# One scatter at a time in every third half step, and delta's first half two half steps later: a layer of a state-space block and routed experts on one core

## The chip, the cores and the metric

The kernel runs on one core of a Trainium2 chip. The metric is the time of one execution on the device in microseconds (us). The kernel before takes 786.18 us (the median of 3 runs, 785.83 to 788.18).

## What is computed

The input x holds 4 sequences of 1024 tokens with 128 features (4096 tokens in all). Two sublayers stand one behind the other, each with a layernorm, a scale and a shift from a condition vector in front and a gate behind it:

```python
h = layernorm(x) * (1 + ca) + sa
u = sigmoid(causal_conv(h @ W1 + b1));  gate = sigmoid(h @ W2 + b2)   # 256 channels
xp = u @ x_proj_w                                # 64 + 16 (B) + 16 (C) columns
delta = softplus(xp[:, :64] @ dt_proj_w + dt_proj_b)
s[d, n] = exp(delta[d] * A[d, n]) * s[d, n] + delta[d] * B[n] * u[d]  # along time, 16 states
y[d] = sum_n s[d, n] * C[n] + u[d] * D[d]
x = x + ga * ((y * gate) @ Wo + bo)
h = layernorm(x) * (1 + cb) + sb
x = x + gb * experts(h)                          # 2 of 8 experts per token, inner size 352
```

All numbers are float32.

## The kernel before

**Segments and steps.** The 4096 tokens are cut into 8 segments of 512 (two per sequence). A segment has features on the partitions, in two halves a = 0 and 1 of 128 channels. The scan over time goes through 128 steps k: segment s = k // 16 and state n = k % 16. A step has two half steps, one for each half. The code calls a half step of a segment a gap: gap = 2n + a, 0 to 31. The 16 steps of one segment are window s. Windows -2 and -1 come ahead of the scan (the prologue) and have no steps.

**One step, engine by engine.** POOL (line 536) and ACT (line 980) scale S = (delta u) B[n], token rows on partitions, in four pieces (`scale_in`, two steps ahead). PE turns S into PSUM by transposes (`turn_in`, line 715, one step ahead). ACT makes dA = exp(delta A) (line 988). DVE scans each half (line 1278) into a slot of `ring`. POOL multiplies the two scanned halves with C[n] (line 556). PE adds the product to y in PSUM by transposes that accumulate (`add_state`, line 724, three steps later). In the even windows POOL also keeps the last state (line 552). Each engine has its own written-out order of work; semaphores hold it where it needs another's result. DVE's scans of half step g come ahead of its other work of half step g. PE's turn of step k + 1 stands in step k and waits until a PSUM bank is free, that is, for an earlier scan.

**The other work, hung into the half steps.** Each engine has a `gap_work(gap, window)`, called in each half step, that does pieces of other segments: `front` (layernorm, the two input products, the convolution as four taps, gate) for segment window + 2 from half step 10 on, else window + 1; `project` (xp, delta, B, delta times u) for segment window + 1; `tail` (output product, second layernorm, router) for segment window - 1 or - 2; and the routing for segment window - 2. POOL's `gap_work` of both half steps of a step comes behind that step's product (lines 546 to 560).

**delta, in `project`.** DVE makes delta of the first half in half steps 19 and 20 and of the second in 22 and 23 (`softplus`, lines 1085 to 1097). PE transposes the halves into the PSUM bank FB (line 656), once both halves of delta are there, because the bank holds intermediates of the softplus until then (line 655). DVE multiplies each transposed half by u (line 1074, the product at 1082) and so writes duT, from which S of the next segment is scaled. The half transposed second waits for the product of the first, as both use FB. ACT and POOL wait for the second product before the first scaling of a segment (lines 534 and 977).

**The scatters, in POOL's `gap_work`.** For the segment window - 2 the router has chosen 2 experts per token and DVE the rows (`positions`, half step 8). From half step 9 on POOL writes the token rows to the table in HBM by indirect DMAs of 128 rows of 136 floats (`scatter`, line 464): 4 chunks of 128 tokens times 2 choices, 8 in all. `scatter_ready` (line 471) writes the tokens' places and waits for the rows. Windows 2 to 7 have them for segments 0 to 5; those of segments 6 and 7 are issued later between the experts' tiles (line 563). In half step 19 POOL also refines the second layernorm's factors (line 497).

**The hand-over.** SP waits for every scatter of the first three sequences (lines 398 and 399), then loads the experts' token tiles one by one (line 402). PE, when the last three products have been added, turns the first tile (line 860), and then works through the 78 tiles with what is left of the tail and the routing beside them (`tile_schedule`, line 301).

The order of the pieces on POOL in one step:

```python
if k + 2 < STEPS:
    scale_in(k + 2)
pool.wait_ge(scanned, (k + 1) * HALVES)
...
nc.gpsimd.tensor_tensor(ring[:, k % RING], ring[:, k % RING],
                        Cb[:, group_ % 2, own, :].unsqueeze(1).to_broadcast([P, HALVES, BANK]),
                        ALU.mult).then_inc(prod_ready, 1)
gap_work(2 * n, s)
gap_work(2 * n + 1, s)
```

Of the kernel before, what the change touches and what calls it, by code (L numbers as in the profile page):

```python
# [15 lines left out]
EXPERTS, INTER, TOPK = 8, 352, 2  # L16
# [46 lines left out]
def act_scaled(k):  # L63

    return sum(CS - pool_chunks(j) for j in range(k + 1))


def pool_scaled(k):
    return sum(pool_chunks(j) > 0 for j in range(k + 1))


def adaln_kernel(nc, xT_d, w1_d, w2_d, wo_d, xproj_d, dtw_d, alog_d, conv_d, cols_d, bo_d, router_d,
# [6 lines left out]
    with ctx:  # L79
# [204 lines left out]
        def places(gap, window):  # L284


            front = window + 2 if gap >= FRONT else window + 1
            inner_ = window + 1
            tail_ = window - 1 if gap >= TAIL_GAP - 1 else window - 2
            return tuple(f if 0 <= f < SEGS else None for f in (front, inner_, tail_))  # L290
# [3 lines left out]
        def routed(window):  # L294

            return window - 2 if 0 <= window - 2 < SEGS else None

        def group_of(f):
            return int(f >= SHARED_SEGS)
# [140 lines left out]
        def _(pool):  # L440
# [23 lines left out]
            def scatter(f, c, j):  # L464

                g = f % SEG
                nc.gpsimd.indirect_dma_start(token_rows[group_of(f)],  # L467
                                             bass.IndirectOffsetOnAxis(ap=pos[:, j, g * CS + c:g * CS + c + 1], axis=0),
                                             h2r[:, j, g * CS + c, :], None).then_inc(written[g], 16)

            def scatter_ready(f):


                b, g = divmod(f, SEG)
                cut_ = slice(g * CS, (g + 1) * CS)
                wait(pool, written[g], writes(b))
                pool.wait_ge(read["rows"], f + 1)
                nc.gpsimd.tensor_scalar(h2r[:, :, cut_, HID], place_f[:, :, cut_], float(b * SEQ), None, ALU.add
                                        ).then_inc(places_ready, 1)
                pool.wait_ge(table_cleared, 16 * (CLEARS if group_of(f) else SHARED_CLEARS))  # L480
                pool.wait_ge(read["prefix"], f + 1)
                pool.wait_ge(places_ready, f + 1)

            def refine(v, rs, seeded, steps, base, done):

                seeded()
                nc.gpsimd.tensor_scalar(rs[1], v, LN_EPS, None, ALU.add).then_inc(steps, 1)
                pool.wait_ge(steps, base + 1)
                nc.gpsimd.tensor_tensor(rs[1], rs[1], rs[0], ALU.mult).then_inc(steps, 1)
                pool.wait_ge(steps, base + 2)  # L490
                nc.gpsimd.tensor_tensor(rs[1], rs[1], rs[0], ALU.mult).then_inc(steps, 1)
                pool.wait_ge(steps, base + 3)
                nc.gpsimd.tensor_scalar(rs[1], rs[1], -0.5, 1.5, ALU.mult, ALU.add).then_inc(steps, 1)
                pool.wait_ge(steps, base + 4)
                nc.gpsimd.tensor_tensor(rs[2], rs[1], rs[0], ALU.mult).then_inc(done, 1)

            def tail_refine(f):
                refine(tstat[:, :, 1], [trs[:, i, :] for i in (1, 2, 3)], lambda: pool.wait_ge(tseed, f + 1),
                       tstep, 4 * f, trs_ready)

            def add_bias(b):
                pool.wait_ge(stat_filled, SEG * (b + 1))
                nc.gpsimd.tensor_scalar(xT[:, b * SEQ:(b + 1) * SEQ], xT[:, b * SEQ:(b + 1) * SEQ], gabo[:, b:b + 1], None,  # L503
                                        ALU.add).then_inc(gabo_added, 1)

            def gap_work(gap, window):
                _, _, tail_ = places(gap, window)
                if window == -1 and gap == 5:
                    add_bias(0)
                if window == -1 and gap in (13, 14, 15):  # L510
                    add_bias(gap - 12)
                if window == -1 and gap == 19:
                    refine(fstat[:, FIRST:, 1], [frs[:, i, FIRST:] for i in (1, 2, 3)], lambda: pool.wait_ge(fseed[1], 1),
                           fstep[1], 0, fstep[1])
                    pool.wait_ge(fstep[1], 5)
                    nc.gpsimd.tensor_tensor(frs[:, 4, FIRST:], fstat[:, FIRST:, 0], frs[:, 3, FIRST:], ALU.mult).then_inc(fstep[1], 1)
                    pool.wait_ge(fstep[1], 6)
                    nc.gpsimd.tensor_scalar(frs[:, 4, FIRST:], frs[:, 4, FIRST:], -1.0, None, ALU.mult).then_inc(frs_ready[1], 1)
                if tail_ is not None and gap == 19:
                    tail_refine(tail_)  # L520
                f = routed(window)
                if f is not None and gap in (9, 14, 20, 26):
                    if gap == 9:
                        scatter_ready(f)
                    for j in range(TOPK):
                        scatter(f, (9, 14, 20, 26).index(gap), j)

            def scale_in(k):
                s, n = divmod(k, NSTATE)
# [11 lines left out]
            for window in (-2, -1):  # L541
                for gap in range(GAPS):
                    gap_work(gap, window)
# [35 lines left out]
        def _(pe):  # L579
            def product(out, lhsT, rhs, start=True, stop=True):  # L580
                return nc.tensor.matmul(out, lhsT, rhs, start=start, stop=stop)  # L581

            def turn(out, block_in, start=True, first=0):
                at = slice(first, first + block_in.shape[0])
                return nc.tensor.matmul(out, block_in, ident[at, at],  # L585
                                        is_transpose=True, start=start, stop=True, skip_group_check=True)
# [3 lines left out]
            def fill(name, where, count, work):  # L590
                if last_read[where]:
                    pe.wait_ge(*last_read[where])
                work(BANKS[where]).then_inc(filled[name], 1)
                last_read[where] = (read[name], count)

            def turns(name, where, count, area):

                def work(out):
                    for c in range(CS):
                        last = turn(out[:, c * P:(c + 1) * P], area[:, c * P:(c + 1) * P])  # L600
                    return last
                fill(name, where, count, work)
# [40 lines left out]
            def project(gap, f):  # L643
                if gap in (3, 6):
                    a = (gap - 3) // 3
                    fill(f"dt{a}", "FB", f + 1,
                         lambda out: product(out, dtw[:, a * P:(a + 1) * P], xp[0:DTRANK, :]))
                if gap == 9:
                    def work(out):
                        for c in range(CS):  # L650
                            last = turn(out[:, c * NSTATE:(c + 1) * NSTATE], xp[DTRANK:DTRANK + NSTATE, c * P:(c + 1) * P],
                                        first=DTRANK)
                        return last
                    fill("bt", "FB", f + 1, work)
                    last_read["FB"] = (delta_ready, HALVES * (f + 1))
                if gap in (22, 26):
                    a = (gap - 22) // 4
                    turns(f"dT{a}", "FB", f + 1, delta[:, f % 2, a, :])

            def tail(gap, f):  # L660
# [395 lines left out]
        def _(dve):  # L1056
# [15 lines left out]
            def project(gap, f):  # L1072
                if gap in (19, 20, 22, 23):
                    softplus((gap - 19) // 3, (gap - 19) % 3, f)
                if gap in (24, 27):
                    a = (gap - 24) // 3
                    dve.wait_ge(filled[f"dT{a}"], f + 1)
                    dve.wait_ge(read[f"uT{a}"], f + 1)
                    if f > 1:
                        dve.wait_ge(scaled_act, act_scaled((f - 1) * NSTATE - 1))  # L1080
                        dve.wait_ge(scaled_pool, pool_scaled((f - 1) * NSTATE - 1))
                    V.tensor_tensor(duT[:, f % 2, :, a * P:(a + 1) * P], uT[:, :, a * P:(a + 1) * P],  # L1082
                                    FB.rearrange("p (c d) -> p c d", c=CS), ALU.mult).then_inc(read[f"dT{a}"], 1)
# [383 lines left out]
```

## Time and profile before

| | |
|---|---|
| median of 3 runs | 786.18 us |
| the profiled execution | 785.38 us, of which its span 783.6 |
| mean granted clock of TensorE, as a share of 2.4 GHz | 0.936 |
| busy, of the span: PE, DVE, ACT, POOL | 83%, 72%, 70%, 70% |
| prologue, windows 0 to 7, experts | up to 64 us, 64 to 568, from then on |

Window starts, by DVE's first scan, are at 64, 124, 184, 249, 314, 379, 445 and 506 us. PE, DVE, ACT and POOL are TensorE, VectorE, ScalarE and GpSimd. PEld is the loading of weights. A row that ends in `<-` names what ended an engine's idle time, with the line of the releasing instruction. "issue" is idle time for which the profile shows no wait. Times are us from the start of the span unless a row says otherwise.

### The profile page before, as it was taken

Reading aid. Unit: us, or ns where it says so; the run is one execution under the profiler, and the core shown is the slowest. Engines: PE = TensorE matmul, PEld = TensorE weight load, DVE = VectorE, ACT = ScalarE, POOL = GpSimd, SP = SyncE. Lnnn points to the kernel's source line nnn. Section 1 sums busy time; section 2 is a strip of 40 time slices with the busy share of each in tenths; the row PEclk is TensorE's granted clock in tenths of the full one; section 3 lists DMA queues with packets and bytes.
Section 4 is the critical chain, followed back from the end, with each engine's and each line's share of the span. In section 5 each row is a group of like instructions: output and inputs, shape, how many; then the busy total and the mean of one; then the engine's idle time right before and its main releaser. Section 6 shows DMA issues by size and latency. Waiting matters only on the chain.

```text
span 783.6 us, 14888 instructions
## 1 busy us (share of the span) xinstructions
PE 648.4 (83%) x4536; PEld 544.9 (70%) x4536; DVE 567.7 (72%) x1181; ACT 552.3 (70%) x1030; POOL 551.6 (70%) x534
## 2 busy tenths in 40 slices
PE   3868879969879888978987987687678999999991
PEld 3334757857757667766775766676667999999991
DVE  5066679889797988968979788898744565555775
ACT  3258969969887986986988698687526655666540
POOL 2056969978899888889979889988915555544440
PEclk9999989989999999999999999989879999999996
DMA  6050777886622951221111221161001222224433
GB/s 211 17 150 2 192 178 172 209 211 160 231 68 82 288 165 69 90 97 68 63 62 69 94 84 62 69 182 68 17 25 54 60 77 74 75 72 131 141 99 128
DMA packets 76205, 85.50 MB, mean 109 GB/s; under 512 B 6848, under 2 KB 67072, under 8 KB 72032
## 3 DMA queue, kind: packets, MB, share of 16 engines
q1 hardware_dynamic: 70432, 72.87, 32.4%
q0 software_dynamic: 4544, 9.58, 3.6%
q10 hardware_dynamic: 1152, 2.10, 0.7%
q8 instruction: 39, 0.64, 0.4%
q14 instruction: 38, 0.31, 0.1%
HBM read 52.68 MB, written 31.84 MB: 108 GB/s over the span
## 4 chain that ended last, share of the span: by engine, by line
PE 42%; POOL 20%; ACT 13%; DVE 12%; issue 10%; DMA 2%; SPq 1%; ACTq 0%; POOLq 0%; DVEq 0%
PE psum L581 26%; PE psum L585 15%; POOL ring L556 13%; DVE ring L1278 4%; ACT S L980 4%; ACT dA L988 4%; POOL S L536 3%; POOL token_rows L467 3%; DVE xn L1062 1%; DVE psum L1091 1%; DVE delta L1097 1%; SPq L415 1%; PE psum L740 1%; POOL state L552 1%; ACT L921 1%
## 5 line engine op out<-in xcount | busy, mean ns | idle before, releaser
L556 POOL TENSOR_TENSOR ring<-ring,Cb 128x1024 f32<-128x1024 f32 x128 | 302.6, 2366 | 29.4 <-DVE ring L1278 24.2
L585 PEld LDWEIGHTS psum<-ident,S 128*128 128x128 f32 x1024 | 126.8, 148 | 121.9 <-issue 82.3
L585 PE MATMUL psum<-ident,S 128*128 128x128 f32 x1024 | 165.8, 288 | 52.4 <-POOL S L536 17.7
L980 ACT ACTIVATE S<-duT,BT 128x256 f32<-128x256 f32 x376 | 163.6, 502 | 55.4 <-PE psum L585 30.4
L988 ACT ACTIVATE dA<-delta,A 128x512 f32<-128x512 f32 x256 | 178.6, 716 | 6.8 <-DVE ring L1278 6.7
L585 PE MATMUL psum<-ident,ring 128*128 128x128 f32 x1056 | 162.9, 285 | 16.0 <-DVE ring L1421 13.2
L1278 DVE TENSOR_TENSOR_SCAN ring<-dA,state,psum 128x512 f32<-128x512 f32 x128 | 158.9, 1268 | 17.9 <-PE psum L585 17.5
L1278 DVE TENSOR_TENSOR_SCAN ring<-dA,psum 128x512 f32<-128x512 f32 x128 | 151.4, 1209 | 22.8 <-PE psum L585 14.4
L585 PEld LDWEIGHTS psum<-ident,ring 128*128 128x128 f32 x1056 | 131.1, 148 | 17.5 <-issue 14.3
L573 POOL DMA_INDIRECT results<-xn,result_at x78 | 75.4, 967 | 96.1 <-DVE xn L1401 88.0
L581 PE MATMUL psum<-uT,S 128*128 128x128 f32 x936 | 119.8, 279 | 0.5 <-issue 0.5
L581 PEld LDWEIGHTS psum<-uT,S 128*128 128x128 f32 x936 | 113.4, 196 | 1.3 <-issue 1.3
L1032 ACT COPY S<-gateup_w 128x736 f32 x78 | 62.7, 805 | 56.7 <-PE psum L581 55.8
L1406 DVE TENSOR_TENSOR S<-S,psum 128x384 f32<-128x384 f32 x78 | 43.2, 554 | 61.2 <-ACT S L1042 55.4
L536 POOL TENSOR_TENSOR S<-duT,BT 128x256 f32<-128x256 f32 x120 | 80.7, 673 | 8.8 <-DVE duT L1082 8.4
L467 POOL DMA_INDIRECT token_rows<-h2r,pos x64 | 63.7, 995 | 21.1 <-issue 14.3
L581 PE MATMUL psum<-hT,w1c 128*128 128x512 f32 x128 | 69.9, 645 | 3.6 <-ACT hT L868 2.8
L581 PE MATMUL psum<-soft,S 128*128 (+1 forms) x468 | 65.3, 276 | 1.9 <-DVE S L1406 1.9
L581 PEld LDWEIGHTS psum<-soft,S 128*128 128x128 f32 (+1 forms) x468 | 58.6, 192 | 2.5 <-issue 2.5
L1042 ACT ACTIVATE S<-psum 128x384 f32<-128x384 f32 x78 | 38.2, 490 | 26.2 <-PE psum L581 25.4
L503 POOL TENSOR_SCALAR xT<-xT,gabo 128x1024 f32<-128x1024 f32 x4 | 11.4, 2870 | 35.4 <-PE psum L585 26.6
L585 PE MATMUL psum<-ident,delta 128*128 128x128 f32 x64 | 13.6, 352 | 26.6 <-DVE delta L1097 26.6
(203 smaller groups left out, 781.3 us busy)
## 6 DMA issues: line engine op xcount, KB each, us to landing
Cb<-c_rows SPq DMA_DIRECT2D x32, 1024.0 KB, 4.8
token_rows<-zeros SPq DMA_DIRECT2D x34, 544.0 KB, 9.2
uT<-token_rows SPq DMA_DIRECT2D x78, 68.0 KB
ring<-results SPq DMA_DIRECT2D x16, 256.0 KB, 4.7
xT<-in_xT SPq DMA_DIRECT2D x4, 512.0 KB, 5.0
out_T<-xT ACTq DMA_DIRECT2D x8, 256.0 KB, 2.0
stage<-in_xT SPq DMA_DIRECT2D x6, 256.0 KB, 6.7
gateup_w<-in_gate SPq DMA_DIRECT2D x1, 1408.0 KB, 8.3
```

Source lines behind the costliest of these rows:

```text
L467: nc.gpsimd.indirect_dma_start(token_rows[group_of(f)], bass.IndirectOffsetOnAxis(ap=pos[:, j, g * CS + c:g * CS + c + 1], axis=0), h2r[:, ...
L536: nc.gpsimd.tensor_tensor(S[:, k % S_SLOTS, CS - own:, :], duT[:, s % 2, CS - own:, :], BT[:, s % 2, CS - own:, n:n + 1].to_broadcast([P, ...
L556: nc.gpsimd.tensor_tensor(ring[:, k % RING], ring[:, k % RING], Cb[:, group_ % 2, own, :].unsqueeze(1).to_broadcast([P, HALVES, BANK]), AL ...
L573: nc.gpsimd.indirect_dma_start(results, bass.IndirectOffsetOnAxis(ap=result_at[:, t % (2 * XS_SLOTS):t % (2 * XS_SLOTS) + 1], axis=0), ob[ ...
L581: return nc.tensor.matmul(out, lhsT, rhs, start=start, stop=stop)
L585: return nc.tensor.matmul(out, block_in, ident[at, at], is_transpose=True, start=start, stop=True, skip_group_check=True)
L980: nc.scalar.activation(S[:, k % S_SLOTS, c, :], duT[:, s % 2, c, :], ACT.Identity, scale=BT[:, s % 2, c, n:n + 1]).then_inc(scaled_act, 1)
L988: nc.scalar.activation(dA[:, (k * HALVES + a) % DA_SLOTS, :], delta[:, s % 2, a, :], ACT.Exp, scale=A[:, a, n:n + 1]).then_inc(da_ready, 1)
L1032: nc.scalar.copy(both_w[:, par % 2, :], gateup_w[:, ds(e * 2 * INTER, INTER + NIN * P)]).then_inc(weights_copied, 1)
L1042: nc.scalar.activation(silu[:, par % 2, :], PG(par)[:, 0:NIN * P], ACT.Silu).then_inc(silu_ready, 1)
L1278: V.tensor_tensor_scan(ring[:, k % RING, a, :], dA[:, (k * HALVES + a) % DA_SLOTS, :], db(k, a), state[:, n, a:a + 1] if s % SEG else 0.0, ...
L1406: V.tensor_tensor(innerT[:, par % 2, :], silu[:, par % 2, :], PU(par)[:, 0:NIN * P], ALU.mult).then_inc(inner_ready, 1)
```

## The change

In POOL's `gap_work` the 8 scatters of a segment, in pairs in half steps 9, 14, 20 and 26, are issued one by one in half steps 9, 12, 15, 18, 21, 24, 27 and 30, in the same order. On PE the transposes of delta's first half stand in half step 24 and not in 22; those of the second half stay in 26. On DVE delta times u of the first half stands in half step 25 and not in 24; that of the second stays in 27. Nothing else differs.

```diff
                 f = routed(window)
-                if f is not None and gap in (9, 14, 20, 26):
+                if f is not None and 9 <= gap and gap % 3 == 0:
                     if gap == 9:
                         scatter_ready(f)
-                    for j in range(TOPK):
-                        scatter(f, (9, 14, 20, 26).index(gap), j)
+                    scatter(f, (gap - 9) // 3 // TOPK, (gap - 9) // 3 % TOPK)
...
-                if gap in (22, 26):
-                    a = (gap - 22) // 4
+                if gap in (24, 26):
+                    a = (gap - 24) // 2
                     turns(f"dT{a}", "FB", f + 1, delta[:, f % 2, a, :])
...
-                if gap in (24, 27):
-                    a = (gap - 24) // 3
+                if gap in (25, 27):
+                    a = (gap - 25) // 2
                     dve.wait_ge(filled[f"dT{a}"], f + 1)
```

## Rows read from the trace of the kernel before

**Rows 1.** Stretch of window 5: PE, PEld, DVE, ACT, POOL busy; clock, DMA, GB/s.

```profile
379.00:445.00 66.00, 56.92 (x369) 44.87 (x368) 54.80 (x84) 53.83 (x107) 56.30 (x48) 0.92 0.21 74
```

**Rows 2.** Waits, whole span: us in total, times, longest.

```profile
PE psum L585 <- DVE delta L1097: 26.6, 8, 5.0
```

**Rows 3.** Timeline of PE in window 5: start, us, what, idle before.

```profile
403.64 1.08 PE L585 MATMUL psum<-ident,S 128*128 128x128 f32 x4 [2.65 <-issue]
...
423.62 0.63 PE L585 MATMUL psum<-ident,S 128*128 128x128 f32 x4 [0.95 <-ACT S L980]
...
428.05 1.11 PE L585 MATMUL psum<-ident,delta 128*128 128x128 f32 x4 [3.37 <-DVE delta L1097]
...
430.66 1.92 PE L581 MATMUL psum<-hT,w1c 128*128 128x512 f32 x2
```

**Rows 4.** Timeline of DVE in window 5.

```profile
433.63 1.28 DVE L1278 TENSOR_TENSOR_SCAN ring<-dA,state,psum 128x512 f32<-128x512 f32 x1 [2.30 <-PE psum L585]
...
438.58 0.69 DVE L1082 TENSOR_TENSOR duT<-uT,psum 128x512 f32<-128x512 f32 x1 [1.32 <-PE psum L585]
```

**Rows 5.** Timeline of POOL in window 5.

```profile
400.56 1.07 POOL L467 DMA_INDIRECT token_rows<-h2r,pos  x1 [0.81 <-POOL h2r L478]
...
402.92 0.62 POOL L536 TENSOR_TENSOR S<-duT,BT 128x256 f32<-128x256 f32 x1
...
410.85 2.37 POOL L556 TENSOR_TENSOR ring<-ring,Cb 128x1024 f32<-128x1024 f32 x1 [1.54 <-DVE ring L1278]
...
437.34 2.36 POOL L556 TENSOR_TENSOR ring<-ring,Cb 128x1024 f32<-128x1024 f32 x1 [2.62 <-DVE ring L1278]
```

**Rows 6.** Timeline of POOL in windows 0 and 1, products 13 and 14.

```profile
116.61 0.19 POOL L552 COPY state<-ring 128x2 f32<-128x2 f32 x1 [1.26 <-DVE ring L1278]
...
120.98 0.19 POOL L552 COPY state<-ring 128x2 f32<-128x2 f32 x1 [1.18 <-DVE ring L1278]
...
175.65 2.36 POOL L556 TENSOR_TENSOR ring<-ring,Cb 128x1024 f32<-128x1024 f32 x1 [1.47 <-DVE ring L1278]
...
180.02 2.36 POOL L556 TENSOR_TENSOR ring<-ring,Cb 128x1024 f32<-128x1024 f32 x1 [1.45 <-DVE ring L1278]
```

**Rows 7.** Waits of POOL, a stretch for each of windows 2 to 7.

```profile
POOL state L552 <- DVE ring L1278: 3.4, 4, 1.2
...
POOL ring L556 <- DVE ring L1278: 5.2, 5, 1.7
...
POOL state L552 <- DVE ring L1278: 2.7, 4, 1.2
...
POOL ring L556 <- DVE ring L1278: 6.5, 5, 2.6
...
POOL state L552 <- DVE ring L1278: 1.6, 3, 0.8
...
POOL ring L556 <- DVE ring L1278: 5.1, 4, 2.3
```

**Rows 8.** Timeline of PE in the prologue.

```profile
55.53 1.11 PE L585 MATMUL psum<-ident,delta 128*128 128x128 f32 x4 [4.99 <-DVE delta L1097]
...
56.44 3.79 PE L581 MATMUL psum<-hT,w1c 128*128 128x512 f32 x6
```

**Rows 9.** Timeline at the scan's end; landing of its last two scatters; DMA issues.

```profile
565.40 0.96 POOL L467 DMA_INDIRECT token_rows<-h2r,pos  x1 [0.30 <-issue]
...
566.38 4.67 POOL L556 TENSOR_TENSOR ring<-ring,Cb 128x1024 f32<-128x1024 f32 x2
...
569.56 5.60 SPq L407 DMA_DIRECT2D uT<-token_rows  x5
...
572.87 0.42 PE L585 MATMUL psum<-ident,uT 128*128 128x128 f32 x1
...
DMA to landing us min/median/max: 3.0/3.2/3.4
...
cT<-in_cT SPq DMA_DIRECT2D x1, 2.0 KB, 1.7
```

## The prediction, made from the rows above
> **What bounds the kernel now.** I read the table by stretches first. In window 5, which stands for the six windows that scatter, POOL is busy 56.30 of 66 us, DVE 54.80, ACT 53.83, and PE's 56.92 are stretched by a clock of 0.92 [rows 1]. No engine is full: the window is set by waits that pass round the ring DVE, PE, POOL. So I then read who waits for whom. The one PE wait that the change names is that for delta, 26.6 us in 8 waits, one per segment [rows 2]. I followed it through window 5 engine by engine.
>
> First place, the transposes of delta. PE comes to half step 22 and waits 3.37 us for the delta that DVE makes in half step 23, and then transposes it at the half clock: four transposes last 1.11 us, and the next tap (two matmuls) 1.92 [rows 3]. PE is normally a step ahead of DVE; this wait takes the lead away, so DVE's scans now wait for PE: 2.30 us before the third of them, and 1.32 before the second half's product [rows 4]. POOL's product 13 waits 2.62 us for its scan [rows 5].
>
> Second place, the pair of scatters behind product 4. From the first scatter at 400.56 until S is scaled again at 402.92, POOL does nothing for PE [rows 5]. PE stands idle 2.65 us (the row says issue; the S that it turns was scaled until 403.54) and comes back at the half clock, 1.08 us for four transposes [rows 3]; DVE's scans come late behind it, and POOL's product 7 waits 1.54 us for one [rows 5].
>
> When both places are relieved POOL is next: its own instructions and their issue gaps fill all of a window but the waits for scans, 1.6 to 6.5 us in windows 2 to 7 [rows 7]. The gain can't be larger than those waits, however early PE and DVE come.
>
> **The change, part by part.** Read from the diff, only the first half moves by much: its transposes from half step 22 to 24, its product with u from 24 to 25. The second half stays at 26 and 27.
>
> On PE the first half is moved past a turn of S, a state addition and a tap of half step 23, then a turn and an addition of 24, and the tail's transposes of hn. All need only what is there, and PE does them in the time in which it waits now. The bank FB is held until half step 27 as before. On DVE the product moves behind one scan, so scan 25 comes 0.69 us earlier [rows 4]. Nobody but the second transposes waits for it: ACT and POOL wait for the second product alone. A new wait can be seen: PE reaches the first transposes behind the turn of step 13, which needs POOL's scaling behind the scatter of step 10. That is 1 scatter there in place of 2.
>
> Prologue (window -1). PE waits 4.99 us for delta; one tap of three that fill 3.79 us moves into that wait [rows 8], so both halves and the first scans come 3.79/3 = 1.3 us earlier.
>
> Windows 0 and 1 scatter nothing, and POOL waits at products 12, 13 and 14. Product 12 comes 0.69 earlier; the waits at 13 and 14 go, because two scans with a product of u between them (2 x 1.28 + 0.69 = 3.25 us) last hardly longer than POOL's own step (180.02 less 175.65 less the wait, 2.9). Window 0: 0.69 + 1.26 + 1.18 = 3.1. Window 1: 0.69 + 1.47 + 1.45 = 3.6 [rows 4, 6].
>
> Windows 2 to 7. In window 5 the wait of 2.62 goes with the delta wait. The wait of 1.54 goes because one scatter less stands behind product 4: second scatters cost 0.30 + 0.96 = 1.26 us [rows 9], PE's idle falls to 1.4, and DVE gets its turned S earlier. The other 6.5 - 1.54 - 2.62 = 2.3 us lie in the first steps, where DVE has the routing; a larger lead of DVE hides part, from nothing to all, and I take half, 1.2. So 5.3 of 6.5. Window 3 has the same shape: 5.3/6.5 of 5.2, 4.3. Window 7 has no delta: (1.54 + 1.2)/(6.5 - 2.6) = 0.7 of 5.1, 3.6. Windows 2, 4 and 6, in which POOL also copies states, have 3.4, 2.7 and 1.6 us of waits and none at the delta; half of 7.7, 3.9 [rows 7]. Together 17.1, with bounds of 8 (waits by scatters and delta alone, half of them) and 24.
>
> Scatters. Eight singles against four pairs: a first scatter takes 1.07, a second 0.30 + 0.96 [rows 5, 9]; equal within 0.2, so nothing by itself. Their DMAs stay on POOL's queue with the same bytes. Each one delays the scaling behind it, now in eight steps by 1.2 us and not in four by 2.5. What has to wait for their landing (the next rows and places of the same buffer) comes most of a window later.
>
> End of the scan. The last of window 7's eight scatters now stands behind the last product (half step 30), not two products before it. The last product thus comes 1.3 us earlier, but SP's first load of the experts' tokens waits for that scatter. Today it is issued at 565.40, the first load at 569.56, 4.2 us later; PE turns the tile at 572.87 without waiting, 1.8 us after the last product's end at 571.05 [rows 9]. The scatter will start 0.2 after that end. The load's own landing shows no row; it lies between 1.7 us (the shortest of any load that the profile lists, of 2 KB) and 3.3 (572.87 less 569.56) [rows 9]. PE so turns the tile 0.2 + 4.2 + 1.7 = 6.1 to 7.7 us after the last product, 4.3 to 5.9 later than today. I take 4.3, as PE did not wait today. Everything of the expert stage stands behind this turn in PE's order, and all of it moves.
>
> The Trainium skill's page "DMA: Bandwidth & Descriptors" (section on the anatomy of one DMA, gpsimd path) says that such a transfer costs about 2.0 us whatever its size, most of it the receipt of the write, and so speaks against a late last scatter. By its fit an estimate for the 128 rows of 544 bytes is 2.2 us, the price above would be 3.5 and the sum 0.8 us better; the 3.0 to 3.4 us that the last two scatters took to land decide [rows 9].
>
> Sum: -1.3 - 3.1 - 3.6 - 17.1 - 1.3 + 4.3 = -22.1. The profiled execution took 785.38 us (span 783.6 and 1.8 around it), 0.8 less than the median of 786.18. So 763.3 there, **764 as median**.
>
> **The rivals.**
> A, the forecast: POOL becomes the bound of the windows. 764; its own range is 756 to 771, from the first-step waits and the landing.
>
> B, the half clock stays. PE is thinly used around half steps 22 to 24 and may drop its clock even without one long idle. Then the first half, a tap, two turns, two additions and the second half, six sets of four transposes of 0.87 (428.05 to 430.66 holds three) and a tap of 1.9, take 7.1 us against 4 x 1.28 + 0.69 = 5.8 for DVE's four scans and a product, and 1.3 us come back in each of windows 0, 1, 3 and 5: 769. Against it: the idle of 0.95 before half step 22 did not lower the clock in that stretch; the row of 428.05 is the first slow one. For it: idles of 2.65 and 3.37 did [rows 3].
> The Trainium skill's page "TensorE: Matmul & The Clock Gate" (Part 1, what's actually happening) has the halved clock as the default that only activity releases. By that rule B would hold; the rows so far give it a small chance.
>
> C, POOL's waits only move. The pairs now fill the time in which DVE does the softplus and normalising; with one scatter there, POOL comes to products 11 and 12 earlier and waits. Then only the prologue and windows 0 and 1 gain: -1.3 - 3.1 - 3.6 - 1.3 + 4.3 = -5, 781.
>
> D, slower: the hand-over to the experts decides. SP's load, queued behind the last scatter, holds PE for 4.3 us, up to 5.9. If the stages before yield under 3 us, as they would if POOL's stream were full already, the time rises: 786.2 + 4.3 - 1.3 = 789. The waits of windows 0 and 1, where POOL has no scatter to do, speak against it.
>
> **How the numbers follow.** A 0.57, B 0.17, C 0.16, D 0.08; 0.02 for more waits gone than I count. The range takes A, B and C: 756 to 782. About 0.3% (2.4 us) is what a measurement can tell from no change. Faster: A, B, the rest and nearly all of C, 0.88; slower D, 0.08; same 0.04.
>
> **What would show it.** The wait for delta of PE falls from 26.6 us to under 8, and the clock shows no half level at the delta in windows 0 to 6. Products 13 and 14 of windows 0 and 1 follow without wait. POOL's waits for scans in windows 2 to 7 fall to about a third. Windows 2 to 6 shrink by 1 to 6 us each, the odd ones most. At the end PE idles some 4 us behind the last additions until its first token tile is there, and the stage of the experts is as long as before. If the waits for scans stay, C holds; if windows are as long as now, D; if PE still waits long at half step 24, the step on the delta is wrong.

## The result and the profile after

The changed kernel takes 760.76 us (median of 8 runs, 757.95 to 761.97) against 785.96 (8 runs, 783.55 to 788.33): a ratio of 0.9676, 95% interval 0.9655 to 0.9696, or 25.2 us less. The forecast was 764. The profiled execution took 757.06 us (span 755.3), 3.7 below the median; the reason stands at the end of this section.

First window 5, in the columns of [rows 1]. The stretch is 61 us and no longer 66. POOL is busy 57.14 of it, 94%, and PE's clock went from 0.92 to 0.97.

```profile
361.00:422.00 61.00, 54.69 (x376) 43.96 (x375) 55.58 (x85) 54.57 (x109) 57.14 (x49) 0.97 0.21 80
```

Then the waits: of PE over the whole span, and of POOL in windows 2 to 7 (175.7 to 542.2 us). The wait for delta falls from 26.6 us in 8 waits to 1.8 in 2. POOL's waits for scans in these windows were 24.5 us by the six rows of [rows 7]; 5.8 are left, under a quarter.

```profile
PE psum L584 <- DVE delta L1096: 1.8, 2, 1.1
```

```profile
POOL ring L555 <- DVE ring L1277: 3.6, 6, 1.0
POOL state L551 <- DVE ring L1277: 2.2, 3, 1.0
```

PE in window 5, to be read beside [rows 3]. Both transposes of delta follow at full clock (0.60 for four, 1.11 before) and without a wait. One long idle is left in this stretch: 2.10 us ahead of the turn of step 12. Behind it PE runs at the half level for 3.4 us; from 407.66 on it is at the full one (two taps in 1.02 us, 1.92 in [rows 3]).

```profile
404.22 1.09 PE L584 MATMUL psum<-ident,S 128*128 128x128 f32 x4 [2.10 <-issue]
...
407.66 1.02 PE L580 MATMUL psum<-hT,w1c 128*128 128x512 f32 x2
...
409.83 0.60 PE L584 MATMUL psum<-ident,delta 128*128 128x128 f32 x4
...
413.73 0.60 PE L584 MATMUL psum<-ident,delta 128*128 128x128 f32 x4
```

POOL in the same stretch shows why. Behind product 9 stand a scatter and the five small operations that refine the layernorm's factors, and only then S of step 12 is scaled. From 389 us to the end of the window POOL has no wait for a scan: operation follows operation, with up to 0.17 us ahead of a scatter.

```profile
398.60 2.36 POOL L555 TENSOR_TENSOR ring<-ring,Cb 128x1024 f32<-128x1024 f32 x1
401.13 1.01 POOL L467 DMA_INDIRECT token_rows<-h2r,pos  x1 [0.17 <-issue]
402.21 0.22 POOL L487 TENSOR_SCALAR trs<-tstat 128x4 f32<-128x4 f32 x1
...
403.51 0.61 POOL L535 TENSOR_TENSOR S<-duT,BT 128x256 f32<-128x256 f32 x1
404.08 2.37 POOL L555 TENSOR_TENSOR ring<-ring,Cb 128x1024 f32<-128x1024 f32 x1
```

DVE waits 0.56 and 0.85 us for the transposed halves, and its scans there wait no more (in [rows 4] a scan waited 2.30 and the second product 1.32).

```profile
407.45 2.45 DVE L1277 TENSOR_TENSOR_SCAN ring<-dA,state,psum 128x512 f32<-128x512 f32 x2
410.46 0.69 DVE L1081 TENSOR_TENSOR duT<-uT,psum 128x512 f32<-128x512 f32 x1 [0.56 <-PE psum L584]
411.07 2.45 DVE L1277 TENSOR_TENSOR_SCAN ring<-dA,state,psum 128x512 f32<-128x512 f32 x2
414.37 0.69 DVE L1081 TENSOR_TENSOR duT<-uT,psum 128x512 f32<-128x512 f32 x1 [0.85 <-PE psum L584]
```

At the end of the scan (timeline of POOL, SP and PE) the last product ends at 542.15 and was at 571.05 before [rows 9]: 28.9 us earlier. The last scatter starts 0.16 us behind it, SP's first load 3.49 us behind that, and PE turns the tile after another 1.89: 5.54 us after the last product where it was 1.82.

```profile
537.48 4.67 POOL L555 TENSOR_TENSOR ring<-ring,Cb 128x1024 f32<-128x1024 f32 x2
542.31 1.01 POOL L467 DMA_INDIRECT token_rows<-h2r,pos  x1 [0.17 <-issue]
...
545.80 7.89 SPq L407 DMA_DIRECT2D uT<-token_rows  x6
...
547.69 0.45 PE L584 MATMUL psum<-ident,uT 128*128 128x128 f32 x1 [4.39 <-DMA uT<-token_rows]
```

The chain that ended last, by engine, has to be read with care:

```profile
PE 41%; ACT 30%; POOL 10%; issue 9%; DVE 6%; DMA 2%; SPq 1%; ACTq 0%; POOLq 0%; DVEq 0%
```

It gives POOL 10% and ACT 30% of the span. Cut to windows 2 to 5 (175.7 to 421.7 us), ACT has 63% to 76% of each window in it, and POOL next to nothing. The experiments below find the opposite for windows 2 to 6.

Counted from product to product (from the first product of a window to that of the next, window 7 to the end of its last product), the windows changed so, in us:

| window | 0 | 1 | 2 | 3 | 4 | 5 | 6 | 7 | sum |
|---|---|---|---|---|---|---|---|---|---|
| predicted | -3.1 | -3.6 | -1.7 | -4.3 | -1.4 | -5.3 | -0.8 | -4.9 | -25.1 |
| measured | -3.6 | -4.3 | -1.3 | -4.1 | -3.1 | -5.5 | -1.9 | -5.0 | -28.8 |

(The predicted row splits the even windows' half by window, and has the scatter of 1.3 in window 7.) So -0.1 ahead of the first scan, -28.8 in the windows and +3.7 at the hand-over bring PE's first tile 25.2 us earlier, 572.87 to 547.69, which is what the medians differ by. The rest of the profiled execution is shorter by 3.1 as well (210.7 to 207.6), and that is no effect of the edit: in the profiled executions of the eleven kernels below, with the same work there, that stage took 205.7 to 211.8, with a granted clock of 0.96 in the shortest and 0.93 in the longest.

### The profile page after: what moved, and what is told of

It is laid out like the page before. It is cut to its first block, busy times and chain, and to the rows that moved or that the text cites. A ratio compares the mean times of both kernels' runs of the same rounds, so it can differ in the third digit from the quotient of the medians.

```text
span 755.3 us, 14888 instructions
## 1 busy us (share of the span) xinstructions
PE 632.3 (84%) x4536; PEld 531.8 (70%) x4536; DVE 565.9 (75%) x1181; ACT 552.4 (73%) x1030; POOL 553.0 (73%) x534
## 4 chain that ended last, share of the span: by engine, by line
PE 41%; ACT 30%; POOL 10%; issue 9%; DVE 6%; DMA 2%; SPq 1%; ACTq 0%; POOLq 0%; DVEq 0%
PE psum L580 27%; PE psum L584 14%; ACT S L979 10%; ACT dA L987 9%; POOL ring L555 6%; POOL token_rows L467 2%; POOL S L535 1%; ACT xn L885 1%; DVE ring L1277 1%; ACT L920 1%; ACT soft L912 1%; ACT soft L913 1%; ACT soft L920 1%; DMA uT<-token_rows 1%; ACT u L890 1%
## 5 line engine op out<-in xcount | busy, mean ns | idle before, releaser
L584 PE MATMUL psum<-ident,S 128*128 128x128 f32 x1024 | 163.4, 284 | 61.5 <-issue 25.2
L584 PEld LDWEIGHTS psum<-ident,S 128*128 128x128 f32 x1024 | 123.0, 146 | 129.2 <-issue 82.5
L584 PE MATMUL psum<-ident,ring 128*128 128x128 f32 x1056 | 160.9, 283 | 15.0 <-DVE ring L1420 12.5
L584 PEld LDWEIGHTS psum<-ident,ring 128*128 128x128 f32 x1056 | 129.1, 147 | 16.6 <-issue 13.6
L580 PE MATMUL psum<-hT,w1c 128*128 128x512 f32 x128 | 67.8, 626 | 6.3 <-ACT u L890 3.5
L580 PE MATMUL psum<-soft,S 128*128 (+1 forms) x468 | 65.3, 275 | 1.9 <-DVE S L1405 1.9
L580 PEld LDWEIGHTS psum<-soft,S 128*128 128x128 f32 (+1 forms) x468 | 58.5, 192 | 2.5 <-issue 2.5
L1385 DVE COPY uT<-psum 128x128 f32<-128x128 f32 x78 | 22.5, 288 | 16.7 <-PE psum L584 16.5
```

What stands on the lines that cost most here:

```text
L584: return nc.tensor.matmul(out, block_in, ident[at, at], is_transpose=True, start=start, stop=True, skip_group_check=True)
```

## The experiments

Theory: POOL's own stream becomes the bound of the windows that scatter, once the wait for delta and the pairs of scatters are gone. Rivals: the half clock is what is left (B), or one of the two parts does it all. Each kernel ran beside the kernel before; a difference without a ratio is against that kernel's median there (785.78 us for `e1_delta_only` to `e4_last_early`, 786.23 for `e5_pool_light` to `e8_both`, 786.98 for the last three).

### One part alone

`e1_delta_only` is the kernel before with the second and third piece of the diff, `e2_scatters_only` with the first piece alone.

> Only delta's first half is moved (transposes in half step 24, product with u in 25); the scatters stay in pairs. Theory (POOL's waits for scans are what can be gained): windows 0 and 1, which scatter nothing, are as short as with the whole change (55.4 and 56.1 us by DVE's first scans), window 5 loses its wait of 2.6 us and window 3 its 1.1, the wait behind the pair at product 4 stays; in all 12 to 15 us faster, 771 to 774. Rival (the two parts only work together, because the pair of scatters at step 10 still holds back what PE turns ahead of delta): windows 2 to 7 stay as before and only 8 us are gained, 778.

> Only the scatters are issued one by one; delta stays in half steps 22 and 24. Theory: windows 0 and 1 as before (59.5 and 59.9 us), the wait of POOL's product 7 (1.1 to 2.3 us in windows 2 to 5 and 7, 7.7 in all) goes, the last product comes 1.3 us earlier for the scatter behind it, and the hand-over costs 3.7; in all 4 to 6 us faster, 780 to 782. Rival (a lead won in the first half of a window is lost again at the delta wait, to which PE comes no matter when): the hand-over decides, 786 to 789.

Measured: 767.62 us, ratio 0.9800 (0.9763 to 0.9837), and 776.75, ratio 0.9901 (0.9869 to 0.9933). So -18.2 and -9.0, together -27.2 against -25.2 for the whole: the parts nearly add up. From the first scan to PE's first tile the profiles have -13.5 for delta, -9.5 for the scatters and -25.1 for both. Delta alone thus yields there what was expected of it (12 to 15), and 4.6 us of its profile's gain lie in the stage of the experts, which it does not touch. The scatters alone yield more than the 4 to 6 expected. Windows 0 and 1, which scatter nothing, have with the first alone the lengths of the whole change (by first scans 55.5 and 56.1 us; 55.4 and 56.1). POOL's waits for scans in windows 0 to 7 were 41.9 us before; they are 28.6 with the delta alone, 30.5 with the scatters alone and 15.5 with both.

One window of `e1_delta_only` became longer: window 6, by first scans 65.3 us against 61.1 before, by products 65.8 against 63.4. The wait that the prediction flagged is there, as the pair still stands at step 10. The transposes of delta stand behind the turn of step 13, that turn behind POOL's scaling, and the scaling behind two scatters. POOL, PE and DVE around it:

```profile
479.93 1.08 POOL L467 DMA_INDIRECT token_rows<-h2r,pos  x1 [0.16 <-issue]
481.31 0.96 POOL L467 DMA_INDIRECT token_rows<-h2r,pos  x1 [0.30 <-issue]
482.29 0.63 POOL L536 TENSOR_TENSOR S<-duT,BT 128x256 f32<-128x256 f32 x1
```

```profile
483.02 1.09 PE L585 MATMUL psum<-ident,S 128*128 128x128 f32 x4 [2.75 <-issue]
```

```profile
486.71 0.69 DVE L1082 TENSOR_TENSOR duT<-uT,psum 128x512 f32<-128x512 f32 x1 [4.40 <-PE psum L585]
```

DVE stands 4.40 us, but of POOL's waits for scans in this window (3.8 us, 1.6 before) only 0.49 are here, at product 13. The largest stands at step 7, where the edit changes nothing (PE, then POOL):

```profile
455.32 1.09 PE L585 MATMUL psum<-ident,S 128*128 128x128 f32 x4 [3.23 <-ACT S L980]
463.71 0.19 POOL L552 COPY state<-ring 128x2 f32<-128x2 f32 x1 [2.21 <-DVE ring L1278]
```

In the kernel before, PE idles as long at this place (3.22 us), but four transposes behind it take 0.63 us, and POOL does not wait. So most of what POOL lost in window 6 came with the half clock behind an idle that was there before. That the two parts of the change need each other in this window is not shown.

### The half clock by itself

`e3_warm` leaves the kernel before as it is and fills PE's wait for delta with transposes of the identity into a bank that nobody reads then:

```diff
+                if gap == 22 and 1 <= f < SEGS - 1:
+                    pe.wait_ge(*last_read["FA"])
+                    for _ in range((24, 32, 16, 24, 16, 24)[f - 1]):
+                        turn(FA[:, 0:P], ident[:, :])
                 if gap in (22, 26):
```

> The kernel before, with 16 to 32 transposes of the identity into a free PSUM bank on PE ahead of delta's first transposes in windows 0 to 5, so that PE works through most of its wait (1.7 to 3.5 us of it) and the order is unchanged. Theory (about half of what delta costs is the halved clock behind the wait, half is PE's lost lead): the clock stays full behind the wait, the second half's transposes come 2 to 3 us sooner behind the first, and the time falls by 4 to 8 us, 778 to 782. Rival 1 (only the lead counts): no change, 785 to 788. Rival 2 (the clock is nearly all of it): as much as moving delta, 771 to 774.

Measured: 774.05 us, ratio 0.9874 (0.9838 to 0.9909), -11.7. PE in window 5:

```profile
418.58 2.78 PE L585 MATMUL psum<-ident 128*128 128x128 f32 x24
422.11 0.66 PE L585 MATMUL psum<-ident,delta 128*128 128x128 f32 x4 [0.75 <-DVE delta L1101]
...
429.12 0.60 PE L585 MATMUL psum<-ident,delta 128*128 128x128 f32 x4
```

PE is no earlier free than before, and the order is the same; only the clock stays up. POOL's waits for scans fall by 11.9 us, from 41.9 to 30.0, which is the gain. At products 12 to 15 of windows 0 to 5, behind delta's first transposes, they were 13.6 us before; they are 6.9 here and 2.2 in `e1_delta_only`. So six tenths of what moving delta takes away there was the half clock behind the wait, and the rest the wait itself; the expectation had said about half.

Another 4.4 us went at product 7 of windows 4, 5 and 7, far from the added transposes. PE and POOL in window 5:

```profile
399.19 0.63 PE L585 MATMUL psum<-ident,S 128*128 128x128 f32 x4 [2.63 <-issue]
404.90 2.38 POOL L556 TENSOR_TENSOR ring<-ring,Cb 128x1024 f32<-128x1024 f32 x1
```

The pair of scatters and PE's idle behind it are as before (2.65 in [rows 3]), but the four transposes take 0.63 us and not 1.08, and POOL's wait of 1.54 for product 7 is gone. So there, too, the price was the half clock and not the idle. Why the clock stayed up at a place that the edit does not touch is not shown.

### Is POOL the bound

`e4_last_early` is the changed kernel with window 7's scatters in half steps 9, 12, 15, 18, 21, 23, 25 and 27, so that the last of them stands ahead of the last two products (read below). On this base, `e5_pool_light` gives ACT the piece of S that POOL scales in four steps of windows 2 to 6; `e6_step8` moves the scatter of half step 18 to 17, away from the refinement, against the last half-clock stretch; `e8_both` does both.

```diff
 def pool_chunks(k):
     s = k // NSTATE
+    if 2 <= s < SEGS - 1 and k % NSTATE in (7, 13, 14, 15):
+        return 0
```

> e4_last_early, and in windows 2 to 6 ACT scales the whole of S in steps 7, 13, 14 and 15, where POOL has one of four pieces else: 0.62 us less for POOL and 0.42 more for ACT in each, 2.5 and 1.7 us a window. Theory (behind the change POOL's own stream is what a window lasts): windows 2 to 6 shrink by 1.5 to 2.5 us each, 8 to 12 us in all, 744 to 748. Rival (ACT, which the chain of the changed kernel names most, is the bound, or PE with its half clock): no change or up to 5 us slower, 754 to 761.

> e4_last_early, but the scatter of half step 18 stands in 17, so that it no longer stands in the step with the refinement of the layernorm (1.4 us on POOL). Theory (POOL is the bound, and its stream is as long as before): PE's idle of 2.1 us ahead of step 12 and the half clock behind it go, but the time stays within 1.5 us of e4_last_early (755.4), 754 to 757. Rival (PE's late turn and its half clock still cost): 2 to 3 us in each of windows 2 to 6, 742 to 746.

> e5_pool_light and e6_step8 together. Theory: with POOL's stream shorter by 2.5 us a window PE's idle ahead of step 12 can become the next wait, so that taking it away adds 0 to 5 us to what e5_pool_light gains, 740 to 748. Rival (neither is the bound): 754 to 757.

Measured: `e5_pool_light` 748.20 us, ratio 0.9527 (0.9491 to 0.9563); `e6_step8` 756.95, ratio 0.9632 (0.9594 to 0.9671); `e8_both` 746.85, ratio 0.9504 (0.9468 to 0.9539); their base 755.41, ratio 0.9622 (0.9591 to 0.9653), and 0.9607 when it ran again. Window 5's stretch in `e6_step8`, and PE ahead of step 12 there:

```profile
361.00:422.00 61.00, 53.32 (x376) 42.07 (x375) 55.46 (x85) 54.43 (x109) 57.05 (x49) 1.00 0.23 80
```

```profile
404.33 0.63 PE L585 MATMUL psum<-ident,S 128*128 128x128 f32 x4 [1.53 <-issue]
```

The idle falls from 2.10 to 1.53 us and the clock is 1.00, but the time does not fall, and windows 2 to 6 have by products the base's lengths within 0.1 us. POOL's waits for scans there are the base's too, row for row (here the base, 177.1 to 483.2 us):

```profile
POOL ring L556 <- DVE ring L1278: 2.3, 4, 0.7
POOL state L552 <- DVE ring L1278: 2.2, 3, 1.0
```

The changed kernel run once more (`e9_changed_again`, below) shows the same with no edit at all. There the full clock follows the same idle in windows 2 to 5, and windows 2 to 6 are by products as long as in the first profile, within 0.05 us:

```profile
404.56 0.63 PE L584 MATMUL psum<-ident,S 128*128 128x128 f32 x4 [2.11 <-issue]
```

So the half level that is left costs nothing: PE has time to spare there. `e5_pool_light` takes 4 pieces of 0.57 us (403.51 to 404.08 above), 2.3 us, off POOL in each of windows 2 to 6, and those windows become 2.3, 1.5, 2.3, 1.4 and 2.3 us shorter (in windows 3 and 5 POOL waits 0.8 more for scans); window 7 gives 1.7 back. The work went to ACT, to which the chain gave most: in window 5 ACT is now busy 56.04 of 58.5 us and the window is shorter all the same. With `e6_step8` and `e8_both`, which differ by the pieces alone, it is 10.1 us. The theory, the prediction's A, is shown for windows 2 to 6. ACT is busy 96% of this window and may be the next bound; no run tests that.

```profile
356.80:415.30 58.50, 52.85 (x372) 41.83 (x371) 54.83 (x84) 56.04 (x114) 53.91 (x43) 1.00 0.23 83
```

`e8_both` is the best version found. It is not told apart from `e5_pool_light` (the intervals overlap).

### Why delta times u stands in half step 25

`e7_du24` is `e4_last_early` with DVE's first product with u back in half step 24 (`gap in (24, 27)`), the transposes where the change put them.

> e4_last_early, but delta's first half is multiplied by u in half step 24 again, right behind the delta and ahead of scan 25; its transposes on PE stay in 24. Theory (POOL's waits alone count): DVE stands idle for the transposes in half step 24, scan 25 comes 1 to 3 us later; where POOL has a lead to lose, in windows 0 and 1, about 1 to 2 us come back each, in the others little, 757 to 761. Rival (the product's place is of no effect, the place of the transposes is all): 754 to 756.

Measured: 766.42 us, ratio 0.9733 (0.9689 to 0.9778), 11 more than its base. The cost was expected in windows 0 and 1, 1 to 2 us each, and is 0.6 and nothing there by first scans (56.1 and 56.1 us); windows 2 to 7 lose 2.1, 1.2, 2.2, 1.3, 0.9 and 1.8. PE and DVE in window 2:

```profile
221.37 1.08 PE L585 MATMUL psum<-ident,S 128*128 128x128 f32 x4 [2.15 <-ACT S L980]
...
227.18 0.60 PE L585 MATMUL psum<-ident,delta 128*128 128x128 f32 x4
```

```profile
227.81 0.69 DVE L1082 TENSOR_TENSOR duT<-uT,psum 128x512 f32<-128x512 f32 x1 [3.25 <-PE psum L585]
228.42 3.44 DVE L1278 TENSOR_TENSOR_SCAN ring<-dA,psum 128x512 f32<-128x512 f32 x3
```

PE comes late to the transposes in every window that scatters, as its turn of step 12 waits for the S of POOL and ACT (the row names ACT; here both end at 221.2 to 221.3, POOL's last); DVE then stands 3.25 us with three scans behind the product. One half step later a scan runs in that time. The prediction gave the order on DVE 0.69 us a window; in windows 2 to 6 it is worth 0.9 to 2.2.

### The last scatter and the hand-over

Three places of the last scatter: half step 30 (the changed kernel once more), 29 (only that one moved), 27 (`e4_last_early` twice, with `at = (9, 12, 15, 18, 21, 23, 25, 27)` in window 7).

> The changed kernel, but the eight scatters of window 7 stand in half steps 9, 12, 15, 18, 21, 23, 25 and 27, so that two products follow the last one. Theory: the last product comes 1.3 us later, PE turns the first token tile 1.8 us behind it and not 5.5, net 2.4 us faster than the changed kernel (760.8), 757 to 760. Rival (the tail and the routing beside the first tiles set the pace there, so the late tile costs nothing): as the changed kernel or up to 1.3 us slower, 760 to 762.

> The changed kernel once more, on the same chip as the two runs behind it. 758 to 762; PE turns the first token tile 5.4 to 5.7 us behind the last product.

> e4_last_early once more. Theory (the hand-over waits for the last scatter): the last product 1.2 us later in window 7, the tile turned 1.0 us behind it; 3.4 us under the changed kernel of the same job, and a further gain, which e4_last_early had in its median (5.3), is the clock of the experts' first tiles and comes and goes. Rival (the early scatter gains more than the hand-over): 5 us again.

> The changed kernel with window 7's last scatter in half step 29, ahead of the last product and not behind it; the other seven stay. Theory: the last product comes 1.2 us later, the tile is turned 5.6 us behind product 14's end, that is 2.0 us behind the last product: between the two, 2 to 2.5 us under the changed kernel of the same job. Rival (only a scatter behind the last product costs): as e10_last_early_again.

| last scatter in half step | label | us | ratio | first tile after the last product |
|---|---|---|---|---|
| 30 | `e9_changed_again` | 761.65 | 0.9672 (0.9636 to 0.9707) | 5.58 us |
| 29 | `e11_last_29` | 758.58 | 0.9641 (0.9622 to 0.9660) | 2.09 us |
| 27 | `e10_last_early_again` | 755.49 | 0.9607 (0.9576 to 0.9639) | 0.98 us |
| 27 | `e4_last_early` | 755.41 | 0.9622 (0.9591 to 0.9653) | 0.98 us |

The timeline of SP and PE in `e9_changed_again`, and then with the last scatter in half step 27 (`e10_last_early_again`):

```profile
543.79 1.01 POOL L467 DMA_INDIRECT token_rows<-h2r,pos  x1 [0.17 <-issue]
...
547.26 12.60 SPq L407 DMA_DIRECT2D uT<-token_rows  x7
...
549.20 0.45 PE L584 MATMUL psum<-ident,uT 128*128 128x128 f32 x1 [3.56 <-DMA uT<-token_rows]
```

```profile
537.87 4.67 POOL L556 TENSOR_TENSOR ring<-ring,Cb 128x1024 f32<-128x1024 f32 x2
...
541.21 15.64 SPq L407 DMA_DIRECT2D uT<-token_rows  x8
...
543.53 0.27 PE L585 MATMUL psum<-ident,uT 128*128 128x128 f32 x1
```

The load is issued while the last product still runs, and PE turns the tile without a wait. The time falls by 3.1 and 6.2 us. The stages in the profiles say less: counted from the first scan, the tile's turn comes 1.6 and 4.6 us earlier (the scatter taken forward adds 1.2 us to POOL's work in window 7). The other 1.5 us or so lie within the intervals. A gain in PE's clock on the first tiles, behind the shorter idle, is not borne out: the stage of the experts takes 211.4 us in the profiles of both `e9_changed_again` and `e10_last_early_again`.

## Why the prediction came true, step by step

The mechanism was right in the main: POOL becomes the bound (rival A, the forecast), and the gain has the size of its waits. The terms:

- **Prologue**, -1.3 predicted: -0.1 (first scan 64.29 to 64.16). Half a microsecond is hidden here by what the edit does not touch: delta's first half, made ahead of every instruction that moved, was ready at 52.43 and not 51.93, and the second at 55.98 and not 55.47. From there to the first scan it took 8.2 us, and 8.8 before; in the nine other profiles with delta moved it took 7.0 to 8.6, and in the three without 8.8 to 9.1. PE's wait fell to 1.12 us as one tap moved into it, but PE came to the transposes at the half clock, as before, and the two taps that remain between the halves took 3.15 us where 2/3 of 3.79 is 2.5. The step "both halves and the first scans come 3.79/3 = 1.3 us earlier" so gave half of its size here: it left out that the taps which stay may run at the half clock for longer.

```profile
53.78 1.13 PE L580 MATMUL psum<-hT,w1c 128*128 128x512 f32 x2 [2.74 <-ACT u L890]
56.03 1.12 PE L584 MATMUL psum<-ident,delta 128*128 128x128 f32 x4 [1.12 <-DVE delta L1096]
56.94 3.15 PE L580 MATMUL psum<-hT,w1c 128*128 128x512 f32 x4
```

- **Windows 0 and 1**, -3.1 and -3.6: -3.6 and -4.3. Products 13 and 14 follow without wait, as said; product 12 waits 1.1 and 1.0 less, not 0.69, and a wait of 0.36 at product 15 of window 1 went as well. POOL in window 1 from product 12 on (its first row waits 2.01):

```profile
166.14 2.37 POOL L555 TENSOR_TENSOR ring<-ring,Cb 128x1024 f32<-128x1024 f32 x1 [2.01 <-DVE ring L1277]
...
169.47 2.37 POOL L555 TENSOR_TENSOR ring<-ring,Cb 128x1024 f32<-128x1024 f32 x1
...
172.36 2.37 POOL L555 TENSOR_TENSOR ring<-ring,Cb 128x1024 f32<-128x1024 f32 x1
```

- **Windows 2 to 7**, -17.1 and -1.3 for the scatter: -20.9. The odd ones came within 0.25. The mis-sized term is the half taken of the even windows' waits: of window 2's 3.4 us only 1.2 went, in windows 4 and 6 all (2.7 and 1.6). With them went 0.6 us a window of issue gaps, which single scatters have less of (0.17 ahead of each, against 0.30 ahead of each second one); the scatters themselves took 0.25 longer. The sentence that the gain can't exceed the waits for scans left those gaps out.
- **The wait of 1.54 behind the pair** went, as said, but its price was read wrongly. The prediction had it go because PE's idle of 2.65 falls to 1.4 (it fell to 1.15). `e3_warm` has the pair, an idle of 2.63 and no wait either, as the full clock followed. So the wait was the price of the half clock behind the idle. In the ten profiles with single scatters the idle at this place is at most 2.0 us in windows 2 to 6, the full clock follows it each time, and POOL does not wait at product 7; in the three with pairs it is 2.5 to 3.2, and either level follows.
- **Scatters by themselves**, nothing: close. A single takes 1.01 and 0.17, 8 of them 9.4 us; four pairs took 4 x (0.16 + 1.07 + 0.30 + 0.96), 10.0.
- **Hand-over**, +4.3: +3.7. The load follows the scatter's start by 3.5 us and not 4.2, and lands in 1.9 and not 1.7. The profile gives no landing of that scatter, but in `e9_changed_again`, the same kernel, it landed after 2.3 us and the load followed 1.1 later; before, the scatter took 3.0 [rows 9] and the load came 1.2 behind that. So the 4.2 held a slower landing. By the Trainium skill's "DMA: Bandwidth & Descriptors" (section on the anatomy of one DMA, gpsimd path) a landing of 2.2 was estimated, and with it a price of 3.5 for the hand-over; the 2.3 and 3.7 measured agree with it, the 3.0 of the kernel before does not. That the last scatter holds SP's load, which rival D rested on, is shown by `e9_changed_again` to `e11_last_29`.
- **The new wait** flagged behind step 13 and the scatter of step 10 came one step earlier in the changed kernel: ahead of step 12, where the scatter of half step 18 and the refinement stand together, and it cost nothing. In `e1_delta_only`, with the pair at step 10, it was where the prediction put it; DVE stood 4.40 us for it in window 6, and POOL 0.49.
- **No half level at delta** in windows 0 to 6: held at the transposes in this profile (in `e9_changed_again` window 6 has it, 1.06 us for four, and is no longer for it); one stretch ahead of them is left in each of windows 2 to 6. Rival B, priced at 5 us for windows 0, 1, 3 and 5, did not come. A rule by which the clock stays low until activity releases it (the Trainium skill's "TensorE: Matmul & The Clock Gate", Part 1) did not lead to it: PE came to delta after 5.6 us of unbroken work behind the idle (404.22 to 409.83), and the clock had been full again since 407.66.

The sum was -22.1 and the stages show -25.2 up to the first tile. Against the forecast that is +1.2 from the prologue, -0.5 and -0.7 from windows 0 and 1, -2.5 from windows 2 to 7 and -0.6 from the hand-over. That the prologue's miss and the others go opposite ways is luck.

What was priced on a picture that the runs do not bear out is the share of the clock: the prediction took PE's lost lead as the loss, 3.37 us at delta and 2.65 behind the pair, and `e3_warm` shows that more than half of it came after these idles, at the half clock. The terms came out near since the same waits of POOL measured both.

## What to carry to other kernels

Take the gain of a moved wait from the waits of the engine that will be the bound afterwards, with its issue gaps, and test that bound by moving a little work off that engine: the chain of waits named ACT where a lighter POOL (and a heavier ACT) made it faster. A wait placed ahead of its data can cost twice, once as idle time and once as half clock behind it. So put the waiting instruction behind work that needs nothing, and do the same on the engine that uses the result (`e7_du24`). When a series is spread out, look at its last member: what the next stage's first load waits for belongs ahead of the last long operation.

## What the runs showed that was not expected

- Identity transposes that compute nothing made the kernel before 11.7 us faster (`e3_warm`): in window 5's wait of 3.37 us, 24 of them took 2.78, and the clock was at 2.4 GHz behind it.
- An idle does not decide the clock behind it by its length alone. The idle of 2.10 us ahead of step 12 was followed by 1.06 to 1.09 us for four transposes (1.2 GHz); in a second profile of the same kernel (`e9_changed_again`) an idle of 2.11 in the same place was followed by 0.60 to 0.63 (2.4 GHz). So one profile shows one of several courses that the clock can take.
- The stage of the experts took between 205.7 and 211.8 us in thirteen profiled executions with the same work, on the whole the longer, the lower its granted clock (0.96 to 0.93). With differences of 3 us in question, the medians of several runs decide, and one profile's end does not.
